# A two-group top-k search, logits mostly on VectorE, and an end stage in another order

## The chip, the cores and the metric

The kernel runs on one core of a Trainium2 chip. The core has five engines that run their own instruction streams and meet at semaphores: TensorE (PE, with its weight loads shown as PEld), VectorE (DVE), ScalarE (ACT), GpSimd (POOL) and SyncE (SP), which here only issues DMA transfers. The metric is the device time of one execution in microseconds (us); the kernel before is given as the median of three runs.

## The reference

The input is one sequence of 4096 tokens of width 256. Two layers follow each other, each with a residual and a LayerNorm around it:

```
x  = LN(H + Attn(H))      # linear attention, 16 heads, elu+1 features, own LayerNorm inside
logits = x @ Wr + br      # 8 experts
Sm = softmax(logits)
G, idx = top_k(Sm.T, 512) # every expert picks its 512 best tokens
mid = silu(x[idx] @ W_up[expert // 2] + b_up)      # width 682
y   = zeros.at[idx].add(G * (mid @ W_down + b_down))
out = LN(x + FFN)         # FFN = x-shaped y
```

So each expert chooses tokens (not the other way round); two experts share an up weight, and a token can be chosen by several experts or none. Ties have to be broken as top_k does, by the lower token number.

## The kernel before, in words

All is done in float32. Tokens lie in 32 tiles of 128; a block is four tiles. The program has these stages.

1. **Keys, queries and tokens.** The attention sums over all keys are built first. Then `tokens` walks over the tiles in a software pipeline: attention, projection, two LayerNorms, and `x` stored to two DRAM tables (`table`, from which experts gather, and `ysum`, into which they add). For each tile GpSimd makes the factors `rstd` (line 1248, a power of -1/2) and a shift. The eight logits of a token are not a matmul of `x` but are put together from pieces by `logit_rows` (lines 416 to 428, seven small operations on eight tiles, 64 elements a partition). GpSimd does it for tiles 0 to 7, 8 to 15 and 16 to 23, between the factors of two tiles; VectorE does tiles 24 to 31 when the pipeline has ended.
2. **Softmax and search.** The probabilities `prob` are transposed into 256 columns (`sv`), so that a partition holds one expert. For each expert the 512th largest value is found bit by bit: a round of `search` takes two bits of the float's pattern, so there are 15 rounds. In a round VectorE makes three candidate thresholds (`cand`, L955), counts with three instructions how many values reach each (`junk`, L959), TensorE sums the counts over partitions (L693), and VectorE keeps the largest candidate that still has 512 (L963, L966). Nothing else can start before: the chain VectorE, TensorE, VectorE is serial.
3. **Places.** From the threshold, VectorE works out each chosen token's place in its expert's list (L979 to L1011, some 14 operations of 256 columns). For each expert `spread` makes a one-hot matrix `hot` (L1027), TensorE multiplies it out to token numbers (`lists`, L708), `numbers` turns them into `idx`, and GpSimd gathers the rows (L1292).
4. **Experts.** For each expert TensorE transposes the gathered rows (L721), multiplies up (L734, 24 matmuls; ACT applies silu, L1190), makes the lists of the expert after the next (L708), transposes the next expert's rows, and multiplies down (L755, 48 matmuls). VectorE scales by the gate (L1059), GpSimd adds the rows into `ysum` (L1300). The experts 6 and 7 are not added by DMA: their rows are gathered back from `ysum` (`late_rows`, L1329), summed on VectorE (L1091), and normalised by themselves.
5. **End.** SyncE loads `ysum` back into `h_all` (L533, eight blocks), VectorE takes the moments of each block, GpSimd makes the factors (L1318 to L1324), ACT (tiles 0 to 23) and VectorE (24 to 31) normalise, SyncE stores (L537). Expert 6's rows are written back to `ysum` (L1342) so that expert 7 can gather them (L1329 again); the rows of 6 and then of 7 are scattered over the stored output (L1352), the first of these after all block stores have landed.

The buffers of the end stage (`y_late`, `o_late`, the statistics) lie in the memory of `heads`, so that name stands in the profile for them; `hot` and `mid` lie in `ht_all`. The order of the work is the order in which the code is written for each engine; no scheduler moves it. SyncE's loads of `h_all` wait for three things: `s_ybfree` (the adds of expert 5 have landed), `s_gat[1]`, and `s_ylate` (the first four gathers of `late_rows` have landed).

## Time and profile before

| what | value |
|---|---|
| median of 3 runs | 472.81 us (472.04 to 473.58) |
| the profiled execution's own time | 475.33 us |
| its span in the trace | 473.5 us |
| PE busy | 368.0 us (78%) |
| DVE busy | 214.3 us (45%) |
| POOL busy | 178.6 us (38%) |
| ACT busy | 146.7 us (31%) |

The profiled execution took 2.52 us longer than the median, and 1.83 us of it lie outside the span. Times in the rows below are counted from the span's start. The busy time of an engine is an average over stages of very different kinds: TensorE is busy throughout the experts and nearly idle in the search.

### The profile page before, as it was taken

To read this page: it belongs to the slowest core of one execution; us is meant where nothing else is said; L and a number is where in the kernel's file an instruction comes from. 1 tells how busy PE (TensorE), PEld (TensorE's weight loads), DVE (VectorE), ACT (ScalarE), POOL (GpSimd) and SP (SyncE) were. 2 spreads that over 40 slices of the span, in tenths; PEclk is the share of its full clock that TensorE was granted. 3 is DMA by queue.
4 is the path that set the end of the run, shared out by engine and by line. 5 is a ranking of instruction groups with operands and counts; after the bars stand their busy time and mean duration, and the time that the engine had idled before them with its cause. 6 is when DMAs were issued, how large, how long until landed. Compare 5 with 4: busy or idle time off the path is not lost.

```text
span 473.5 us, 5759 instructions
## 1 busy us (share of the span) xinstructions
PE 368.0 (78%) x1619; PEld 243.3 (51%) x1619; DVE 214.3 (45%) x681; ACT 146.7 (31%) x325; POOL 178.6 (38%) x280
## 2 busy tenths in 40 slices
PE   5899998879988840001369999999999999987830
PEld 3788875547776620000325647474756566552520
DVE  2555645667988767778630121213130301058220
ACT  1443323336766756000013030212112120318320
POOL 0000070003577882000360273735445362626753
PEclk9999998999999895555559999999999999998885
DMA  8834546100234334000030163423524262489531
GB/s 281 267 118 153 177 134 208 43 0 2 91 111 158 132 135 101 0 0 0 6 87 1 46 107 102 92 57 81 127 70 67 72 125 82 66 253 350 175 148 44
DMA packets 45512, 50.56 MB, mean 107 GB/s; under 512 B 8153, under 2 KB 38450, under 8 KB 45490
## 3 DMA queue, kind: packets, MB, share of 16 engines
q1 hardware_dynamic: 39538, 40.21, 26.0%
q0 software_dynamic: 5952, 10.10, 11.0%
q8 instruction: 9, 0.15, 0.1%
q14 instruction: 13, 0.11, 0.1%
HBM read 32.86 MB, written 17.43 MB: 106 GB/s over the span
## 4 chain that ended last, share of the span: by engine, by line
PE 59%; DVE 14%; POOL 10%; issue 6%; DMA 6%; ACT 2%; SPq 1%; POOLq 0%; DVEq 0%; ACTq 0%
PE ps L755 15%; PE ps L734 14%; PE ps L586 6%; PE ps L594 6%; PE ps L570 5%; DVE junk L959 4%; PE ps L708 3%; PE ps L670 3%; PE ps L657 3%; POOL rstd L1248 2%; DMA h_all<-ysum 2%; DMA out<-h_all 1%; POOL out L1352 1%; PE ps L721 1%; SPq L533 1%
## 5 line engine op out<-in xcount | busy, mean ns | idle before, releaser
L755 PE MATMUL ps<-wdn_s,ht_all 128*128 128x256 f32 (+1 forms) x384 | 97.1, 400 | 3.5 <-ACT ht_all L1190 2.0
L734 PE MATMUL ps<-xgt,wup_s 128*128 128x512 f32 (+1 forms) x192 | 90.1, 623 | 3.8 <-ACT ht_all L1190 2.5
L755 PEld LDWEIGHTS ps<-wdn_s,ht_all 128*128 128x128 f32 (+1 forms) x384 | 68.9, 192 | 30.0 <-issue 18.7
L1190 ACT ACTIVATE ht_all<-ps,bup_s 128x512 f32<-128x512 f32 (+1 forms) x48 | 32.9, 686 | 119.5 <-PE ps L734 119.3
L1292 POOL DMA_INDIRECT xg<-table,idx x32 | 34.1, 1066 | 92.0 <-DVE idx L1034 67.1
L1300 POOL DMA_INDIRECT ysum<-yb,idx_add x24 | 48.1, 2005 | 52.5 <-DVE idx_add L1050 39.1
L734 PEld LDWEIGHTS ps<-xgt,wup_s 128*128 128x128 f32 (+1 forms) x192 | 34.3, 186 | 55.1 <-issue 47.6
L1059 DVE TENSOR_SCALAR yb<-ps,gate 128x256 f32<-128x256 f32 x24 | 11.6, 484 | 62.8 <-PE ps L755 62.8
L570 PE MATMUL ps<-wqkv_s,heads 128*128 128x264 f32 x128 | 33.4, 409 | 7.1 <-DMA heads<-xt 5.2
L670 PE MATMUL ps<-wp_s,turned 128*128 128x264 f32 x128 | 35.1, 398 | 0.0
L570 PEld LDWEIGHTS ps<-wqkv_s,heads 128*128 128x128 f32 x128 | 25.8, 203 | 12.0 <-issue 7.4
L594 PE MATMUL ps<-ht_all,wqkv_s 128*128 128x512 f32 x64 | 31.7, 619 | 0.0
L586 PE MATMUL ps<-h_all,heads 128*128 128x258 f32 (+1 forms) x128 | 30.5, 383 | 0.0
L1032 DVE COPY idp<-ps 128x8 f32<-128x8 f32 x8 | 1.3, 166 | 64.6 <-PE ps L708 64.6
L1185 ACT COPY xgt<-ps 128x512 f32<-128x512 f32 x16 | 8.6, 590 | 67.5 <-PE ps L721 67.5
L657 PEld LDWEIGHTS ps<-kvk,qt 128*128 128x128 f32 x128 | 18.6, 193 | 16.6 <-issue 9.2
L693 PE MATMUL ps<-cnt,same 128*128 128x3 bf16 x15 | 2.8, 187 | 31.0 <-DVE junk L959 31.0
L586 PEld LDWEIGHTS ps<-h_all,heads 128*128 128x128 f32 x128 | 24.1, 190 | 4.4 <-DVE heads L793 0.8
L657 PE MATMUL ps<-kvk,qt 128*128 128x136 f32 x128 | 20.2, 286 | 7.8 <-DVE qt L835 6.2
L1248 POOL TENSOR_TENSOR rstd<-ve,cs 128x2 f32<-128x2 f32 (+1 forms) x34 | 26.2, 769 | 0.2
L670 PEld LDWEIGHTS ps<-wp_s,turned 128*128 128x128 f32 x128 | 22.7, 197 | 2.6
L708 PE MATMUL ps<-pay,ht_all 128*128 128x8 bf16 x256 | 16.9, 203 | 8.2 <-DVE ht_all L1027 8.2
(166 smaller groups left out, 508.9 us busy)
## 6 DMA issues: line engine op xcount, KB each, us to landing
wdn_s<-wdn SPq DMA_DIRECT2D x8, 640.0 KB
heads<-xt SPq DMA_DIRECT2D x8, 512.0 KB, 3.7
h_all<-x SPq DMA_DIRECT2D x8, 512.0 KB, 5.5
ht_all<-xtq SPq DMA_DIRECT2D x8, 512.0 KB, 3.6
table<-x SPq DMA_DIRECT2D x32, 128.0 KB, 1.7
ysum<-x SPq DMA_DIRECT2D x32, 128.0 KB, 1.8
...
```

Of the source, the lines that this page charges most:

```text
L570: mm = pe.matmul(ps[:, bank + u, 0:D + E], ht_ring[:, j // 2, c, at:at + P], wqkv_s[:, c, D:W_V], start=(c == 0), stop=(c == C - 1))
L586: mm = pe.matmul(ps[:, 2 + c, 0:HC], key[:, back % 4, u, c * P:(c + 1) * P], h_all[:, bass.ds(i * 8 + (2 * back + u), 1), :].rearrange("p ...
L594: mm = pe.matmul(ps[:, m, :], wqkv_s[:, c, m * P:(m + 1) * P], ht_all[:, c, bass.ds(n * BLK, BLK)], start=(c == 0), stop=(c == C - 1))
L657: mm = pe.matmul(ps[:, 2 + t % 2, c * (P + HH):(c + 1) * (P + HH)], qt[:, c, t * P:(t + 1) * P], kvk[:, c, :], start=True, stop=True)
L670: mm = pe.matmul(bank, turned[:, (t - 1) % TB, c, :], wp_s[:, c, :], start=False, stop=(c == C - 1))
L708: mm = pe.matmul(ps[:, 6, 0:2 * KT], hot[:, :, s], pay[:, s].rearrange("p w k -> p (w k)"), start=(s == 0), stop=(s == NT - 1))
L734: mm = pe.matmul(ps[0:width, f % 2, :], wup_s[:, c, f * P:f * P + width], xgt[:, c, :], start=(c == 0), stop=(c == C - 1))
L755: mm = pe.matmul(ps[:, bank, 0:D], mid[0:rows_, f, j * P:(j + 1) * P], wdn_s[0:rows_, f, :], start=(f == 0), stop=(f == FT - 1))
L1190: act.activation(mid[0:width, f, :], ps[0:width, f % 2, :], ACT.Silu, bias=bup_s[0:width, bass.ds(g, 1), f:f + 1].rearrange("p a f -> p (a ...
L1248: pool.tensor_tensor(rstd[:, tile, first:last], ve[:, t, first:last], cs[:, C_HALF:C_HALF + last - first], ALU.pow).then_inc(s_rs, 1)
L1292: pool.indirect_dma_start(out=xg[:, k, j, :], out_offset=None, in_=table[:, :], in_offset=bass.IndirectOffsetOnAxis(ap=idx[:, k, j:j + 1], ...
L1300: pool.indirect_dma_start(out=ysum[:, :], out_offset=bass.IndirectOffsetOnAxis(ap=idx_add[:, k, j:j + 1], axis=0), in_=yb[:, j, :], in_off ...
```

## The change

- **Logits.** GpSimd makes the logits of tiles 0 to 7 only; VectorE makes those of tiles 8 to 31 in one set of seven operations with 192 elements a partition, at the place where it made the last eight.
- **Search of the first four experts.** The eight experts are split in two groups of four. The values of a group fill 128 columns instead of 256. The first group is searched as before in 15 rounds of two bits, but two of the three counts are VectorE's and the third is ScalarE's (a Sign with an accumulated sum). The patterns are compared as whole numbers in float: first the upper 16 bits, then a key made of the lower 16. The next candidates come from one sum (`level`) and a prepared line (`ahead`) in place of a select and a maximum. Then `choose` makes the places of this group alone.
- **Search of the other four.** It has ten rounds of three bits (`guess` makes seven candidates and seven counts on VectorE, `count_second` sums them on TensorE, `settle` keeps one). Two rounds stand ahead of expert 0, the others inside the experts 0 and 1; the places and the list of expert 4 are made inside expert 2.
- **iotas.** The table that `hot` is compared with is made by GpSimd in the first stage, in memory of its own, and no longer by ScalarE after the softmax.
- **Loops.** The loops over experts are written out; token numbers of all eight experts are kept, so that the copies `idx_add` are gone.
- **End.** SyncE loads `h_all` as soon as `s_ybfree` allows; the two other waits are gone. VectorE takes the moments of three blocks ahead of expert 6's sums, and makes two of the four factor operations; GpSimd does the rest. TensorE's down product of expert 6 uses four banks, so that its last two no longer wait for VectorE. Factors of expert 6 are made ahead of the second `late_rows`; expert 7's rows are handled in two pairs, and normalised by VectorE.

The order of the instructions, first VectorE from the softmax into the search. `sv` and `sv_high` hold the values, `thr` the threshold so far. Before:

```order
L945 TENSOR_TENSOR prob<-lg,mx 128x256
L950 COPY sv<-ps 128x256
L952 COPY sv_high<-sv 128x256
L955 TENSOR_TENSOR cand<-thr,stp 128x3
L959 TENSOR_SCALAR junk,cnt<-sv_high,cand 128x256 x3
L963 SCALAR_TENSOR_TENSOR thr<-ps,cand 128x3
L966 TENSOR_REDUCE thr<-thr 128x1
```

The same place in the changed kernel; the values lie in the memory of `qrel`, the counts' unused output in that of `qexp`:

```order
L995 TENSOR_TENSOR prob<-lg,mx 128x128 x2
L1002 TENSOR_SCALAR qrel<-ps 128x128
L1004 CAST qrel<-qrel 128x128
L1009 TENSOR_SCALAR qexp,cnt<-qrel,stp 128x128 x2
L1034 TENSOR_SCALAR qrel<-ps 128x128
L1015 SCALAR_TENSOR_TENSOR ahead<-stp 128x5
L1018 SCALAR_TENSOR_TENSOR kept,level<-ps,stp 128x3
L1022 SCALAR_TENSOR_TENSOR cand<-stp,level,ahead 128x5
L1009 TENSOR_SCALAR qexp,cnt<-qrel,cand 128x128 x2
```

A round has gone from six VectorE instructions, three of them over 256 columns, to five, two of them over 128; `ahead` stands in front of the wait for TensorE.

Then TensorE from the places to the first expert's up product. `cs,place` is the transpose of the places, `pay,ht_all` a list, `cs,xg` the transposes of gathered rows. Before:

```order
L693 MATMUL ps<-cnt,same 128x3
L690 REGISTER_ALU
L690 COMPARE_AND_BRANCH
L695 MATMUL ps<-totals,same 128x1
L696 MATMUL ps<-totals,before 128x2
L699 MATMUL ps<-cs,place 128x128 x2
L708 MATMUL ps<-pay,ht_all 128x8 x64
L721 MATMUL ps<-cs,xg 128x128 x8
```

In the changed kernel, to the end of expert 0's up product:

```order
L731 MATMUL ps<-cs,place 128x128
L746 MATMUL ps<-pay,ht_all 128x8 x32
L736 MATMUL ps<-cnt,same 128x7 x2
L759 MATMUL ps<-cs,xg 128x128 x8
L746 MATMUL ps<-pay,ht_all 128x8 x32
L772 MATMUL ps<-xgt,wup_s 128x512 x8
L736 MATMUL ps<-cnt,same 128x7
L772 MATMUL ps<-xgt,wup_s 128x512 x2
L772 MATMUL ps<-xgt,wup_s 42x512 x2
L736 MATMUL ps<-cnt,same 128x7
L746 MATMUL ps<-pay,ht_all 128x8 x32
```

The list of expert 1 has moved behind the transposes of expert 0's rows, and two counts of the second group (`cnt,same 128x7`) now stand between the two lists and two more inside the up product.

The diff, cut to what the steps above speak of:

```diff
-                if tile >= 3 and (tile - 3) % CROWS == CROWS - 1 and tile - 2 < NT:
-                    logit_rows(pool, tile - 2 - CROWS, tile - 2)
+                if tile == CROWS + 2:
+                    logit_rows(pool, 0, CROWS)
...
-            logit_rows(dve, NT - CROWS, NT)
+            logit_rows(dve, CROWS, NT)
...
+            pool.tensor_copy(iotas[:], cs[:, C_IOTA:C_IOTA + P].unsqueeze(2).to_broadcast([P, P, NT])).then_inc(s_iotas, 1)
...
-            dve.tensor_tensor(prob[:], lg[:], mx[:].unsqueeze(2).to_broadcast(wide), ALU.mult).then_inc(s_prob, 1)
+            for h in range(2):
+                dve.tensor_tensor(prob[:, h], lg[:, :, EH * h:EH * (h + 1)], mx[:].unsqueeze(2).to_broadcast([P, NT, EH]),
+                                  ALU.mult).then_inc(s_prob, 1)
...
-            def search(r, values, out_):
-                dve.wait_ge(s_thr, r + 1)
-                dve.tensor_tensor(cand[:], thr[:, 0:1].bitcast(I32).to_broadcast([P, CAND]), stp[:, bass.ds(r * CAND, CAND)],
-                                  ALU.bitwise_or).then_inc(s_cand, 1)
...
+            def count(r, values, at):
+                for q in range(CAND - 1):
+                    last = dve.tensor_scalar(junk[:, q, :], values, at[:, 1 + q:2 + q], 0.0, ALU.is_ge, ALU.add,
                                              accum_out=cnt[:, q:q + 1])
                 last.then_inc(s_cnt, 1)
...
+            def step_on(r, line, at):
+                now = S_ROUND + 2 * LANES * line
+                dve.scalar_tensor_tensor(out=ahead[:], in0=stp[:, S_SIGN:S_SIGN + LANES], scalar=at[:, 0:1],
+                                         in1=stp[:, now + 3 * LANES:now + 4 * LANES], op0=ALU.mult, op1=ALU.add).then_inc(s_ahead, 1)
                 dve.wait_ge(s_tot, r + 1)
-                dve.scalar_tensor_tensor(out=thr[:, 1:1 + CAND], in0=ps[:, 1, 0:CAND], scalar=KSEL - 0.5,
-                                         in1=cand[:].bitcast(F32), op0=ALU.is_ge, op1=ALU.mult).then_inc(s_kept, 1)
-                dve.wait_ge(s_kept, r + 1)
-                dve.tensor_reduce(thr[:, 0:1], thr[:], AX.X, ALU.max).then_inc(s_thr, 1)
-
-
+                dve.scalar_tensor_tensor(out=kept[:], in0=ps[:, 1, 0:CAND], scalar=1.0, in1=stp[:, S_LIMIT:S_LIMIT + CAND],
+                                         op0=ALU.mult, op1=ALU.is_ge, accum_out=level[:]).then_inc(s_level, 1)
+                dve.wait_ge(s_ahead, r + 1)
+                dve.wait_ge(s_level, r + 1)
+                dve.scalar_tensor_tensor(out=cand[:], in0=stp[:, now:now + LANES], scalar=level[:, 0:1], in1=ahead[:],
+                                         op0=ALU.mult, op1=ALU.add).then_inc(s_cand, 1)
+                dve.wait_ge(s_cand, r + 1)
...
+            dve.tensor_scalar(over, high, cand[:, 0:1], ABOVE, ALU.is_gt, ALU.mult).then_inc(s_key_low, 1)
+            dve.wait_ge(s_low, 2)
+            dve.scalar_tensor_tensor(out=low_key, in0=high, scalar=cand[:, 0:1], in1=low,
+                                     op0=ALU.is_equal, op1=ALU.mult).then_inc(s_key_low, 1)
+            dve.wait_ge(s_key_low, 2)
+            dve.tensor_tensor(low_key, low_key, over, ALU.add).then_inc(s_key_low, 1)
+            dve.wait_ge(s_key_low, 3)
+
+            for r in range(HIGH, ROUNDS):
+                at = cand[:] if r > HIGH else start_of(HIGH + 1)
...
+            def guess(r):
+
+                dve.wait_ge(s_thr2, r + 1)
+                at = S_STEP2 + r * CAND2
+                dve.tensor_tensor(cand2[:], thr2[:, 0:1].bitcast(I32).to_broadcast([P, CAND2]), stp[:, at:at + CAND2].bitcast(I32),
+                                  ALU.bitwise_or).then_inc(s_cand2, 1)
+                dve.wait_ge(s_cand2, r + 1)
+                for q in range(CAND2):
+                    last = dve.tensor_scalar(junk2[:, q, :], sv2[:], cand2[:, q:q + 1].bitcast(F32), 0.0, ALU.is_ge, ALU.add,
+                                             accum_out=cnt2[:, q:q + 1])
+                last.then_inc(s_cnt2, 1)
+
+            def settle(r):
+
+                dve.wait_ge(s_tot2, r + 1)
+                dve.scalar_tensor_tensor(out=thr2[:, 1:1 + CAND2], in0=ps[:, 7, 0:CAND2], scalar=KSEL - 0.5,
+                                         in1=cand2[:].bitcast(F32), op0=ALU.is_ge, op1=ALU.mult).then_inc(s_kept2, 1)
+                dve.wait_ge(s_kept2, r + 1)
+                dve.tensor_reduce(thr2[:, 0:1], thr2[:], AX.X, ALU.max).then_inc(s_thr2, 1)
...
+            def expert(e):
+                if e == 2:
+                    dve.wait_ge(s_thr2, ROUNDS2 + 1)
+                    choose(1, sv2[:], thr2[:, 0:1])
+                    gates(e + 1)
+                    spread(e + 2)
+                else:
+                    spread(e + 2)
+                    if e < 2:
+                        for r in range(2 + 4 * e, 4 + 4 * e):
+                            guess(r)
+                            settle(r)
+                    numbers(e + 2)
+                    gates(e + 1)
 
                 dve.wait_ge(s_ybfree, e + 2)
                 for j in range(KT):
+                    if e < 2 and j % 2:
+                        guess(4 + 4 * e + j // 2)
                     dve.wait_ge(s_dmm, KT * e + (j + 1))
-                    dve.tensor_scalar(yb[:, j, :], ps[:, 4 + j % 2, 0:D], gate[:, k, j:j + 1], None, ALU.mult).then_inc(s_y, 1)
+                    dve.tensor_scalar(yb[:, j, :], ps[:, 4 + j % 2, 0:D], gate[:, e, j:j + 1], None, ALU.mult).then_inc(s_y, 1)
+                    if e == 2 and j == 0:
+                        numbers(e + 2)
+                    if e < 2 and j % 2:
+                        settle(4 + 4 * e + j // 2)
...
+                    act.activation(signs, high if r < HIGH else low_key, ACT.Sign, bias=at[:, LANES - 1:LANES],
+                                   accum_out=cnt[:, CAND - 1:CAND]).then_inc(s_sign, 1)
...
+                    if e < 2 and f in (3, FT - 1):
+                        count_second(2 + 4 * e + f // 4)
+                    if e == 2 and f == 1:
+                        totals_of(1)
+                    if e == 2 and f == 3:
+                        places_of(1)
+                if e + 2 < E and e != 2:
                     lists(e + 2)
                 if not last:
...
+                        pe.wait_ge(s_y, LATE * KT + (j + 3))
+                    elif e < LATE or j < 2:
+
+                        pe.wait_ge(s_y, e * KT + (j + 1))
                     else:
-                        bank = 4 + j % 2
-                    if not last or j < 2:
-
-                        pe.wait_ge(s_y, e * KT + (j + 1))
+
+                        pe.wait_ge(s_xt, C * E)
...
+                    if e < 2 and j % 2:
+                        count_second(4 + 4 * e + j // 2)
+                    if e == 2 and j == 0:
+                        lists(4)
 
             lists(0)
+            for r in range(2):
+                count_second(r)
+            turn(0)
             lists(1)
-            turn(0, 0, True)
...
             sp.wait_ge(s_ybfree, LATE + 2)
-            sp.wait_ge(s_gat[1], 16 * KT * G)
-            sp.wait_ge(s_ylate, 16 * KT)
...
+            for b in range(3):
+                block_moments(b)
             dve.wait_ge(s_add, 16 * KT * LATE)
             dve.wait_ge(s_ylate, 16 * KT)
-            late_sum(LATE, 0, yb)
-            for j in range(1, KT):
+            for j in range(KT):
                 late_sum(LATE, j, yb)
-                block_moments(j - 1)
-            block_moments(KT - 1)
-
-            for b in range(KT, NB):
+                if j % 2 == 0:
+                    block_moments(3 + j // 2)
+            for b in range(5, NB):
                 block_moments(b)
             dve.wait_ge(s_y, KT * (LATE + 1) + 2)
...
+            def factors(first, count, shifts=True):
 
                 at = slice(first, first + count)
-                pool.wait_ge(s_fmv, first + count)
-                pool.tensor_tensor(fve[:, at], fmv[:, at, 1], cs[:, C_EPS:C_EPS + count], ALU.add).then_inc(s_fve, count)
                 pool.wait_ge(s_fve, first + count)
                 pool.tensor_tensor(frs[:, at], fve[:, at], cs[:, C_HALF:C_HALF + count], ALU.pow).then_inc(s_frs, count)
-                pool.wait_ge(s_frs, first + count)
-                pool.tensor_tensor(fmr[:, at], fmv[:, at, 0], frs[:, at], ALU.mult).then_inc(s_fmr, count)
-                pool.wait_ge(s_fmr, first + count)
-                pool.tensor_tensor(fnm[:, at], fmr[:, at], cs[:, C_NEG:C_NEG + count], ALU.mult).then_inc(s_fnm, count)
+                if shifts:
+                    pool.wait_ge(s_fneg, first + count)
+                    pool.wait_ge(s_frs, first + count)
+                    pool.tensor_tensor(fnm[:, at], fneg[:, at], frs[:, at], ALU.mult).then_inc(s_fnm, count)
 
             def late_rows(k):
 
                 for j in range(KT):
...
-            factors(KT * TB, 2 * TB)
-            factors(KT * TB + 2 * TB, 2 * TB)
+            factors(4 * TB, 2 * TB)
+            factors(6 * TB, 2 * TB, False)
+            factors(NT, KT)
             pool.wait_ge(s_into, 16 * KT)
             late_rows(1)
-            factors(NT, KT)
-
-            def late_out(k, j):
-                pool.wait_ge(s_fin, NT - 2 * TB + KT * k + j + 1)
-                pool.indirect_dma_start(out=out[:, :], out_offset=bass.IndirectOffsetOnAxis(ap=idx[:, k, j:j + 1], axis=0),
-                                        in_=o_late[:, k, j, :], in_offset=None).then_inc(s_late, 16)
-
 
             pool.wait_ge(s_out, 16 * NB)
             for j in range(KT):
-                late_out(0, j)
-            factors(NT + KT, KT)
+                pool.wait_ge(s_fin, NT - 2 * TB + j + 1)
+                pool.indirect_dma_start(out=out[:, :], out_offset=bass.IndirectOffsetOnAxis(ap=idx[:, LATE, j:j + 1], axis=0),
+                                        in_=o_late[:, 0, j, :], in_offset=None).then_inc(s_late, 16)
+            for pair in range(KT // 2):
+                factors(NT + KT + 2 * pair, 2, False)
             pool.wait_ge(s_late, 16 * KT)
```

## Rows read from the trace of the kernel before

**Rows 1.** The page, part 4: chain that ended last, share of span by engine.

```profile
PE 59%; DVE 14%; POOL 10%; issue 6%; DMA 6%; ACT 2%; SPq 1%; POOLq 0%; DVEq 0%; ACTq 0%
```

**Rows 2.** Windows: length, PE, PEld, DVE, ACT, POOL busy, PEclk, DMA, GB/s.

```profile
226.30:243.50 17.20, 6.75 (x72) 4.98 (x72) 8.38 (x18) 1.07 (x2) 8.83 (x7) 0.50 0.18 49
243.50:409.80 166.30, 166.27 (x704) 98.28 (x705) 31.14 (x69) 35.30 (x54) 73.38 (x49) 0.98 0.37 78
```

**Rows 3.** Timeline of POOL in the token pipeline: start, length, engine, line, operation.

```profile
149.64 0.69 POOL L1248 TENSOR_TENSOR rstd<-ve,cs 128x2 f32<-128x2 f32 x1
150.66 0.32 POOL L416 TENSOR_TENSOR lm<-z,kr 128x64 f32<-128x64 f32 x1
...
153.80 0.70 POOL L1248 TENSOR_TENSOR rstd<-ve,cs 128x2 f32<-128x2 f32 x1
...
164.42 0.88 POOL L1248 TENSOR_TENSOR rstd<-ve,cs 128x2 f32<-128x2 f32 x1
...
169.17 0.70 POOL L1248 TENSOR_TENSOR rstd<-ve,cs 128x2 f32<-128x2 f32 x1
```

**Rows 4.** Timeline of VectorE: one logit operation, and one of 256 elements.

```profile
180.26 0.22 DVE L418 TENSOR_TENSOR lm<-lm,rstd 128x64 f32<-128x64 f32 x1
...
182.26 0.43 DVE L937 TENSOR_TENSOR prob<-lg,mx 128x256 f32<-128x256 f32 x1
```

**Rows 5.** Timeline: a round of the search, and the first operation behind the last.

```profile
185.89 0.15 DVE L955 TENSOR_TENSOR cand<-thr,stp 128x3 int32<-128x3 int32 x1
186.08 0.48 DVE L959 TENSOR_SCALAR_CACHE_REDUCE junk<-sv_high,cand 128x256 bf16<-128x256 bf16 x1
...
186.48 0.47 DVE L959 TENSOR_SCALAR_CACHE_REDUCE junk<-sv_high,cand 128x256 bf16<-128x256 bf16 x1
...
187.42 0.18 PE L693 MATMUL ps<-cnt,same 128*128 128x3 bf16 x1 [2.24 <-DVE junk L959]
187.65 0.16 DVE L963 SCALAR_TENSOR_TENSOR thr<-ps,cand 128x3 f32<-128x3 f32 x1 [0.28 <-PE ps L693]
...
188.03 0.16 DVE L955 TENSOR_TENSOR cand<-thr,stp 128x3 int32<-128x3 int32 x1
...
219.39 0.48 DVE L979 TENSOR_SCALAR_CACHE_REDUCE above<-sv,thr 128x256 f32<-128x256 f32 x1
```

**Rows 6.** Timeline of VectorE: the first operation behind the places.

```profile
226.32 0.29 DVE L1021 TENSOR_TENSOR eq<-four_f,cs 128x128 f32<-128x128 f32 x1 [0.15 <-DVE four_f L1011]
```

**Rows 7.** Groups of ACT by form: busy us, mean ns, idle before.

```profile
L1160 ACT ACTIVATE x<-us,shift,rstd 128x256 f32<-128x256 f32 x32 | 19.4, 607 | 10.0 <-POOL shift L1253 9.8
...
L1152 ACT ACTIVATION_READ_ACCUMULATOR squares<-ps 128x1 f32 x32 | 6.3, 195 | 0.0
```

**Rows 8.** Timeline of PE: the first expert's up product.

```profile
243.53 13.27 PE L734 MATMUL ps<-xgt,wup_s 128*128 128x512 f32 x24 [1.35 <-ACT xgt L1185]
```

**Rows 9.** The chain that ended last, experts 1 and 2: start, length, what.

```profile
271.54 10.62 PE ps L734 x24
282.17 2.07 PE ps L708 x32
...
285.17 11.73 PE ps L755 x48
```

**Rows 10.** Timeline of the end stage, POOL and SyncE's queue.

```profile
410.09 1.02 POOL L1329 DMA_INDIRECT heads<-ysum,idx  x1 [3.14 <-POOLq L1312]
...
416.75 7.07 SPq L533 DMA_DIRECT2D h_all<-ysum  x8
...
433.37 1.04 POOL L1342 DMA_INDIRECT ysum<-yb,idx  x1 [2.71 <-DMA h_all<-ysum]
...
444.22 1.06 POOL L1329 DMA_INDIRECT heads<-ysum,idx  x1 [0.48 <-issue]
...
462.16 1.03 POOL L1352 DMA_INDIRECT out<-heads,idx  x1 [1.42 <-ACT heads L1209]
```

**Rows 11.** The chain that ended last, the last block store.

```profile
446.61 6.87 DMA out<-h_all
```

472 lines of the change are left out of this document (261 added, 211 removed).

## The prediction

> **What bounds the kernel now.** I read the chain of waits first [rows 1]: TensorE has 59% of it, VectorE 14%, GpSimd 10%, transfers 6%. So there are stretches with different limits, and each edit has to be priced in its own. The windows show the experts [rows 2]: TensorE is busy 166.27 of 166.30 us there, so nothing can be gained in them, and whatever TensorE gets added is paid in full. The other three stretches are serial. In the token pipeline GpSimd makes a `rstd` every 1.52 us (10.62 us for seven tiles from 153.80 to 164.42 [rows 3]), and each set of logits holds up the next one. In the search a round runs cand, counts, TensorE, keep, cand [rows 5], with no other engine at work. In the end stage the loads of `h_all`, a scatter, a gather and the stores follow one another [rows 10, 11].
>
> **The change part by part.** The sum is made against the profiled execution (475.33 us); the median of the runs shown is 2.52 us lower, and I take the same difference off it.
>
> *Logits.* The sets for tiles 8 to 15 and 16 to 23 leave GpSimd. The `rstd` before and behind them are 4.16 us apart (149.64 to 153.80) and 4.75 us (164.42 to 169.17), against 1.52 for an ordinary tile: 2.64 + 3.23 = 5.87 us [rows 3]. The pipeline ran at 1.52 us ahead of and behind the holes, it never caught up, so I count all of it. VectorE's set grows from 64 to 192 elements: an operation of 64 took 0.22 us, one of 256 0.43 [rows 4], so 1.1 ns an element, 0.14 us more for each of seven: +1.0. Net -4.9. If VectorE, which has its own 1.5 us of work a tile, holds the pipeline below GpSimd's rate, half of the gain remains (-2); that is the one bound, -5.9 the other.
>
> *iotas.* The 128x4096 conversion moves to GpSimd's first stage, where that engine waits for tens of microseconds before its next work; ScalarE is freed after the softmax. Cost nothing; without this cover it would be a few microseconds ahead of the tokens.
>
> *Search of the first group.* From 185.89 to 219.39 there are 15 rounds, 33.5 us [rows 5]. A round now: 0.19 from cand to the first count, 0.40 from count to count, TensorE's sum 1.34 after the first count starts, VectorE again 0.23 later, and 0.38 from there to the next cand, 2.14 in all. After: width 128 takes 0.14 off a count, so they follow at 0.26. The start stays 0.19; with two counts TensorE starts 0.26 plus the tail of the last one (1.34 - 0.80 - 0.14 = 0.40), so 0.66 after the first; its answer 0.23; `level` with an accumulator and `cand` I put at 0.30, a little under the 0.38 of the two instructions they replace. `ahead` (five elements) lies in the wait for TensorE. That is 1.38 a round, 20.7 for 15. The change of key between the halves adds three dependent operations of 128 columns at some 0.3 (0.9), and the two making `low` some 0.4 more than the wait hides. 22.0 in place of 33.5: -11.5. Bounds: if the width saves nothing, 0.28 a round more, -7.3; if a count's time halves with its width, -13.
>
> ScalarE's count must end before VectorE's two. No row shows a Sign over 128 columns. The nearest with pointers for bias and scale is 0.607 us at 256 columns, and the accumulator read behind it 0.195 [rows 7]; 128 columns and one pointer fewer should bring it to some 0.5 to 0.6, against 0.66 for VectorE's counts, so I put it beside them at nothing. The row itself as upper bound, 0.80 plus a hand-over of 0.05, is 0.19 longer than VectorE's way: +2.8 over 15 rounds. The Trainium skill ("ScalarE: Activation LUTs", section on rules for kernel authors) gives about 0.3 us for an ACTIVATE with a pointer as bias and 0.83 ns an element. By it the row would be 0.51 and is longer; a Sign of 128 would be 0.41 by that estimate, and the sum would not change.
>
> *Softmax's end and places.* Three operations and a transpose ahead of the search work on half the width: -0.5. The places ran from 219.39 to 226.32 [rows 5, 6], 6.93 us with 14 operations of 256 columns; each loses 0.14, one of two transposes goes: -2.0 (bounds -1.2 and -3).
>
> *Ahead of the first expert.* The list of expert 1 now stands behind the transposes of expert 0's rows. A list takes 2.07 us [rows 9]; TensorE was idle 1.35 there waiting for ScalarE's copies [rows 8], so +0.7. The first up product took 13.27 us, later ones 10.62 [rows 8, 9], with the granted clock at 0.50 before it [rows 2]: if 2 us of list start TensorE earlier, part of the 2.65 comes back. I keep +0.7, with -1 as the other bound. The two rounds of the second search lie beside the gathers, which take longer than they do.
>
> *Experts 0 to 2.* TensorE gets 8 counts, 2 totals and a transpose. A matmul of a list costs 2.07/32 = 0.065 us in a stream, a lone one from its start to VectorE 0.23 [rows 5]; I take 0.15 for each, +1.6 (0.7 to 2.5), as long as VectorE is in time. A round of `guess` is 0.19 + 6 x 0.26 + 0.40 = 2.15 us to the sum, then 0.23 and 0.38: 2.8. The up product leaves 10.62/3 = 3.5 us between its two counts, so 0.7 is spare. In the down product `guess` stands between two scalings; a quarter of it is 11.73/4 = 2.93 us [rows 9], a scaling of 256 elements some 0.43 [rows 4], so the margin is only some 0.3. Queued behind a late count are the rest of the product and ScalarE's silu. The places of the second group lie beside the up product of expert 2. Upper bound with 128 columns as slow as 256: each round 0.98 longer, some 0.5 us of stall at each of 8, +4.
>
> *End.* SyncE's loads start when the adds of expert 5 land, which also starts GpSimd's late gather at 410.09, and no longer at 416.75 [rows 10]: 6.7 us earlier. What follows is a chain: loads, scatter at 433.37, second late gather at 444.22, the last store landing at 453.48, expert 7's scatter at 462.16. The loads now share the transfer engines with the late gather (0.5 of 4.7 MB, in 16.6 us from 416.75 to 433.37: 1.8 us if all is paid); VectorE's moments grow by two small operations a block, GpSimd's lose two. Four fewer factor operations between the two last scatters gain about a microsecond. I take -6.0. Bounds: nothing, if the stores take it back, and -9. TensorE's last two products for expert 6 no longer wait; they are not in this chain.
>
> Sum: -4.9 - 11.5 - 0.5 - 2.0 + 0.7 + 1.6 - 6.0 = -22.6. 475.33 - 22.6 = 452.7, and on the scale of the medians 472.81 - 22.6 = **450.2 us**.
>
> **Rivals.**
> *A: the end stage gives nothing.* Loads, first stores, the weights of expert 7 and both gathers share the transfer engines; if these are full, an earlier start only stretches the loads. For it: the last store took 6.87 us from its issue [rows 11], with other transfers beside it. Against: between 410.09 and 416.75 only the four gathers are issued [rows 10]. 450.2 + 6 = 456.2.
> *B: narrower operations are not faster.* A count over 128 columns costs what one over 256 does: +4.2 in the search, +1.9 for the places, +4 of stalls: 460.3. Against: 0.22 to 0.43 us between 64 and 256 elements [rows 4].
> *C: ScalarE's count ends last* in each round, +2.8: 453.0. For it the 0.607 us [rows 7].
> *D: the waits inside the experts cost TensorE its clock; slower.* Place: the 8 counts of the second search. If VectorE is late there by 2 us each time and the product behind starts at the lower clock, each costs 2 + 2.65 us (the first expert's excess at the clock of 0.50 [rows 2, 8, 9]). From five such stalls on, the 22.6 us are gone; with all eight it is 450.2 + 37 = 487. Against: the rounds are 0.7 us shorter than their gaps, so 2 us late needs a round twice as long as worked out.
>
> **How the numbers follow.** Forecast 0.60, A 0.16, B 0.07, C 0.12, D 0.05. The forecast's own bounds (search -1.5 to +4, logits -1 to +3, end -3 to +3, the rest 2) taken together as independent give some 5 us to either side, a little more upward. The range 443 to 459 us holds nearly all of the forecast, A and C, and leaves B and D out. About 0.3% (1.4 us) is what a measurement of this kernel can tell from no change; only D reaches 471 or more: faster 0.94, same 0.02, slower 0.04.
>
> **What would show it.** After the change: `rstd` of the last 16 tiles evenly 1.5 us apart; 15 rounds of 1.3 to 1.5 us in which TensorE is released by VectorE and not by ScalarE (C if by ScalarE); seven counts 0.26 us apart (B if 0.40); up products of 10.6 to 10.9 us in experts 1 and 2 with no idle time ahead of the small counts, and no fall of the granted clock (D); loads of `h_all` issued beside the first late gather, and the last scatter some 6 us nearer to the loads' old start (A if not). I am wrong as a whole if the experts' stretch grows by more than 5 us, or if the search keeps more than 28.

## The result, and the profile after

The changed kernel took 448.07 us (median of 4 runs, 446.81 to 448.97) beside 472.97 us before: a ratio of 0.947, 95% interval 0.944 to 0.951. The forecast was 450.2 us, with 443 to 459 as its range. The profiled execution took 448.76 us (span 446.9) against 475.33 us (473.5): 26.6 us less in the spans, 24.9 in the medians. In two later series of six executions each the same kernel stood at 445.37 (0.941, 0.938 to 0.944) and 444.64 us (0.939, 0.936 to 0.942); why it spreads is told below. One execution of the third series, 451.38 us, counts as slow and is not in its ratio.

The spans, cut at events that both traces have (0.69 us from the last `rstd` to VectorE's set, the same in both, is left out):

| stretch | before | after | difference | forecast |
|---|---|---|---|---|
| start to GpSimd's `rstd` at 149.64 before, 150.94 after | 149.64 | 150.94 | +1.3 | 0 |
| from there to the last `rstd` | 29.67 | 23.95 | -5.7 | -5.9 |
| VectorE's last logit set | 1.81 | 2.74 | +0.9 | +1.0 |
| maximum to the search's first operation | 4.08 | 3.66 | -0.4 | -0.5 |
| search of the first group | 33.5 | 22.52 | -11.0 | -11.5 |
| places | 6.93 | 4.90 | -2.0 | -2.0 |
| lists (first comparison, `eq`) to the first up product | 17.21 | 16.41 | -0.8 | +0.7 |
| experts to the landing of expert 5's adds | 165.6 | 166.8 | +1.2 | +1.6 |
| end | 64.4 | 54.3 | -10.1 | -6.0 |

The chain's shares, part 4 of the page, have moved little [rows 1]: TensorE 61%, VectorE 16%, GpSimd 9%; only the transfers went from 6% to 3%.

Timeline after, token stage: GpSimd's `rstd`, VectorE's set of 192 elements, the maximum.

```profile
150.94 0.69 POOL L1383 TENSOR_TENSOR rstd<-ve,cs 128x2 f32<-128x2 f32 x1
...
152.58 0.88 POOL L1383 TENSOR_TENSOR rstd<-ve,cs 128x2 f32<-128x2 f32 x1
...
164.57 0.88 POOL L1383 TENSOR_TENSOR rstd<-ve,cs 128x2 f32<-128x2 f32 x1
...
166.07 0.88 POOL L1383 TENSOR_TENSOR rstd<-ve,cs 128x2 f32<-128x2 f32 x1
...
175.58 0.36 DVE L456 TENSOR_TENSOR lm<-z,kr 128x192 f32<-128x192 f32 x1 [1.16 <-POOL rstd L1383]
...
178.32 0.42 DVE L984 TENSOR_REDUCE mx<-lg 128x32 f32<-128x256 f32 x1 [0.15 <-DVEq L470]
```

The holes of 4.16 and 4.75 us [rows 3] are gone: the tiles follow at 1.49 to 1.64 us up to the one at 172.06, the last two at 1.71 and 1.12. An operation of 192 elements takes 0.36 where 64 took 0.22 [rows 4].

Timeline after, one round of the search and its end, which answers to [rows 5]:

```profile
188.92 0.23 DVE L1022 SCALAR_TENSOR_TENSOR cand<-stp,level,ahead 128x5 f32<-128x5 f32 x1
189.18 0.34 DVE L1009 TENSOR_SCALAR_CACHE_REDUCE qexp<-qrel,cand 128x128 f32<-128x128 f32 x1
...
189.45 0.34 DVE L1009 TENSOR_SCALAR_CACHE_REDUCE qexp<-qrel,cand 128x128 f32<-128x128 f32 x1
...
189.18 0.40 ACT L1319 ACTIVATE qrel<-qrel,cand 128x128 f32<-128x128 f32 x1 [0.94 <-DVE cand L1022]
189.49 0.19 ACT L1319 ACTIVATION_READ_ACCUMULATOR qrel<-qrel,cand 128x1 bf16 x1
...
189.86 0.19 PE L719 MATMUL ps<-cnt,same 128*128 128x3 bf16 x1 [1.25 <-DVE qexp L1009]
...
190.09 0.16 DVE L1018 SCALAR_TENSOR_TENSOR kept<-ps,stp 128x3 f32<-128x3 f32 x1
...
190.36 0.23 DVE L1022 SCALAR_TENSOR_TENSOR cand<-stp,level,ahead 128x5 f32<-128x5 f32 x1
...
204.50 0.35 DVE L1056 TENSOR_SCALAR_CACHE_REDUCE above<-qrel,cand 128x128 f32<-128x128 f32 x1
```

From cand to cand it is 1.44 us instead of 2.14. ScalarE's count is done at 189.68 (189.49 + 0.19), VectorE's second, with the read of its accumulator, at 189.80; TensorE names VectorE as what it waited for. That decides against rival C, by a margin of 0.12 us, and 0.27 from count to count against B.

Timeline after, from the lists to the first up product [rows 8]: the first gather's instruction, the list of expert 1, the first 16 of the 24 matmuls of the up product.

```profile
215.23 1.23 POOL L1429 DMA_INDIRECT xg<-table,idx  x1 [39.24 <-DVE idx L1132]
...
223.84 2.10 PE L746 MATMUL ps<-pay,ht_all 128*128 128x8 bf16 x32 [1.05 <-DVE ht_all L1125]
225.81 9.58 PE L772 MATMUL ps<-xgt,wup_s 128*128 128x512 f32 x16
```

The same gather's instruction before, and VectorE's compare inside which it began:

```profile
232.44 2.29 DVE L1027 TENSOR_TENSOR ht_all<-part_f,heads 128x4096 bf16<-128x4096 bf16 x1
232.71 3.10 POOL L1292 DMA_INDIRECT xg<-table,idx  x1 [52.44 <-DVE idx L1034]
```

After 225.81 TensorE has no idle time through the experts (198.19 of 198.19 us to 424), also not ahead of the eight small counts: no trace of rival D.

Timeline after, the end stage, which answers to [rows 10]:

```profile
392.71 7.70 SPq L564 DMA_DIRECT2D h_all<-ysum  x8
...
393.46 1.02 POOL L1461 DMA_INDIRECT heads<-ysum,idx  x1 [3.07 <-POOLq L1446]
...
403.28 0.48 DVE L1208 SCALAR_TENSOR_TENSOR yb<-ps,gate,heads 128x256 f32<-128x256 f32 x1 [0.60 <-issue]
...
409.62 1.05 POOL L1474 DMA_INDIRECT ysum<-yb,idx  x1 [2.48 <-DVE yb L1208]
...
428.66 1.00 POOL L1485 DMA_INDIRECT out<-heads,idx  x1 [3.71 <-DMA out<-h_all]
...
435.50 1.03 POOL L1492 DMA_INDIRECT out<-heads,idx  x1 [0.43 <-DVE heads L1216]
```

From the landing of expert 5's adds (0.07 us ahead of the loads) the first scatter comes 17.0 us later (24.2 before), the last group of scatters 42.9 later (53.0). Before, the first scatter waited for the landing of the loads [rows 10]; now it waits for VectorE's last sum. TensorE waits nowhere in this stage; before it waited three times, 5.95 us in all, the first two here:

```profile
417.30 3.05 PE L755 MATMUL ps<-wdn_s,ht_all 128*128 128x256 f32 x12 [1.53 <-DVE yb L1091]
...
429.43 8.96 PE L734 MATMUL ps<-xgt,wup_s 128*128 128x512 f32 x16 [2.46 <-ACT ht_all L1190]
```

**Why one program spreads over 5 us** (443.43 to 448.97). Windows after, columns as in [rows 2]:

```profile
84.00:88.00 4.00, 4.00 (x10) 2.15 (x9) 1.51 (x7) 1.26 (x2) 0.00 (x0) 0.57 0.35 122
...
294.00:299.00 5.00, 5.00 (x40) 4.37 (x41) 0.81 (x3) 0.00 (x0) 1.47 (x2) 0.66 0.04 9
```

The same program in its third series:

```profile
74.00:78.00 4.00, 4.00 (x10) 1.73 (x9) 0.95 (x5) 0.66 (x2) 0.00 (x0) 0.61 0.48 167
84.00:88.00 4.00, 3.95 (x18) 2.31 (x17) 1.85 (x7) 1.84 (x3) 0.00 (x0) 1.00 0.01 3
294.00:299.00 5.00, 5.00 (x22) 3.36 (x21) 0.52 (x2) 0.00 (x0) 3.81 (x4) 1.00 0.28 74
```

TensorE's granted clock falls to 0.50, the lower of its two levels, for some 3.4 us at a time while the engine is busy, in one execution at 84 and 296 us, in another at 74 only. Ahead of the falls at 296 and 74 it had been busy without a gap (5.00 of 5.00 us from 290, 3.50 of 3.50 from 70), ahead of the one at 84 for half of the time (1.95 of 4.00 from 80). In the attention part ScalarE copies the queries in blocks (128x512); from one to the third behind it, 10.18 us in a profile without a fall, it is 11.87 with one: 1.7 us each. From the lists' first comparison to the start of expert 5's last add it is 179.4 us in the first profile with its fall at 296, 177.5 and 177.1 in the two others. A hold of 1.66 us in the first stage, which comes and goes as well, is shown under run 8. So whole times within some 3 us of each other say little here, and the experiments below are read by stretches first. What sets the falls off no run shows.

### The profile page after: what moved, and what is told of

It reads as the page before. It is cut to its first block, busy times and chain, and to the rows that moved or that the text cites. A ratio compares the mean times of both kernels' runs of the same rounds, so it can differ in the third digit from the quotient of the medians.

```text
span 446.9 us, 5591 instructions
## 1 busy us (share of the span) xinstructions
PE 363.9 (81%) x1631; PEld 241.4 (54%) x1631; DVE 238.9 (53%) x882; ACT 148.5 (33%) x350; POOL 165.7 (37%) x250
## 4 chain that ended last, share of the span: by engine, by line
PE 61%; DVE 16%; POOL 9%; issue 6%; DMA 3%; ACT 1%; POOLq 0%; SPq 0%; DVEq 0%; ACTq 0%
PE ps L801 16%; PE ps L772 15%; PE ps L621 6%; PE ps L613 6%; PE ps L597 5%; PE ps L746 4%; POOL rstd L1383 3%; PE ps L684 3%; PE ps L697 3%; DVE qexp L1009 2%; DMA out<-h_all 1%; PE ps L759 1%; DMA heads<-ysum,idx 1%; POOL ysum L1436 1%; DVE ht_all L1125 1%
## 5 line engine op out<-in xcount | busy, mean ns | idle before, releaser
L772 PE MATMUL ps<-xgt,wup_s 128*128 128x512 f32 (+1 forms) x192 | 88.4, 613 | 0.0
L1429 POOL DMA_INDIRECT xg<-table,idx x32 | 32.4, 1012 | 93.3 <-DVE idx L1132 55.5
L1436 POOL DMA_INDIRECT ysum<-yb,idx x24 | 40.6, 1690 | 48.1 <-DVE yb L1163 42.6
L697 PE MATMUL ps<-wp_s,turned 128*128 128x264 f32 x128 | 33.7, 385 | 0.0
L1383 POOL TENSOR_TENSOR rstd<-ve,cs 128x2 f32<-128x2 f32 (+1 forms) x34 | 28.2, 829 | 0.2
L1255 ACT ACTIVATE heads<-heads 128x512 f32<-128x512 f32 x16 | 10.1, 630 | 42.0 <-DVE heads L834 42.0
L697 PEld LDWEIGHTS ps<-wp_s,turned 128*128 128x128 f32 x128 | 21.8, 189 | 2.4
L1378 POOL TENSOR_TENSOR ve<-mv,cs 128x2 f32<-128x2 f32 (+1 forms) x34 | 6.8, 201 | 43.6 <-ACT z L1279 39.0
L1264 ACT ACTIVATE qrel<-ps,bq_s 128x512 f32<-128x512 f32 x16 | 11.0, 688 | 31.8 <-PE ps L621 31.8
```

The lines of the kernel that those rows point to most:

```text
L697: mm = pe.matmul(bank, turned[:, (t - 1) % TB, c, :], wp_s[:, c, :], start=False, stop=(c == C - 1))
L772: mm = pe.matmul(ps[0:width, f % 2, :], wup_s[:, c, f * P:f * P + width], xgt[:, c, :], start=(c == 0), stop=(c == C - 1))
L1383: pool.tensor_tensor(rstd[:, tile, first:last], ve[:, t, first:last], cs[:, C_HALF:C_HALF + last - first], ALU.pow).then_inc(s_rs, 1)
L1429: pool.indirect_dma_start(out=xg[:, e % 2, j, :], out_offset=None, in_=table[:, :], in_offset=bass.IndirectOffsetOnAxis(ap=idx[:, e, j:j + ...
L1436: pool.indirect_dma_start(out=ysum[:, :], out_offset=bass.IndirectOffsetOnAxis(ap=idx[:, e, j:j + 1], axis=0), in_=yb[:, j, :], in_offset= ...
```

## The experiments

"Beside" means the changed kernel measured together with the run (445.37 or 444.64 us); the runs 1, 2, 3 and 8 had only the kernel before beside them (474.65 us).

**1. The logits back on GpSimd.**

```diff
-                if tile == CROWS + 2:
-                    logit_rows(pool, 0, CROWS)
+                if tile >= 3 and (tile - 3) % CROWS == CROWS - 1 and tile - 2 < NT:
+                    logit_rows(pool, tile - 2 - CROWS, tile - 2)
...
-            logit_rows(dve, CROWS, NT)
+            logit_rows(dve, NT - CROWS, NT)
```

> The changed kernel with GpSimd making the logits of tiles 0 to 23 in three sets, as before, and VectorE those of the last 8. Theory (the gain of the token stage is GpSimd's two sets between the rstd, less the wider set on VectorE): the holes between the rstd come back, +5.7 us, and the last set on VectorE is 0.93 us shorter: +4.8 us against the changed kernel, 452.9. Rival (the pace of the tiles is set by something else, and the rstd would be as even with the sets on GpSimd): +0 to -0.9, 447.2 to 448.1.

Measured: 450.43 us, ratio 0.952 (0.949 to 0.955). GpSimd's timeline in this run has the hole again:

```profile
149.16 0.69 POOL L1383 TENSOR_TENSOR rstd<-ve,cs 128x2 f32<-128x2 f32 x1
...
153.30 0.70 POOL L1383 TENSOR_TENSOR rstd<-ve,cs 128x2 f32<-128x2 f32 x1
```

From the first `rstd` to the first count it is 75.9 us, against 71.35: +4.6, as the theory has it (+4.8). The whole time of the profiled execution, 449.61 us, shows only 0.9 of it, since there the stretch ahead of the tokens was 1.8 us shorter and the experts, without a fall of the clock, 2.3.

**2. No count on ScalarE.**

```diff
-                for q in range(CAND - 1):
+                for q in range(CAND):
...
-                pe.wait_ge(s_sign, r + 1)
...
```

ScalarE's loop of Signs goes with them.

> The changed kernel with all three counts of a search round on VectorE, and none on ScalarE. Theory (VectorE's second count ends last in a round, 0.12 us behind ScalarE's): each of the 15 rounds grows by one count of 0.27 us: 22.5 us become 26.6, +4.0, the time 452.1. Rival (ScalarE's count, with its read of the accumulator, or the product's wait for it, ends last): less than +2 us, 448 to 450.

Measured: 453.02 us, ratio 0.956 (0.954 to 0.959); the search took 26.51 us against 22.52, +4.0. TensorE's sums are 1.70 apart instead of 1.44:

```profile
186.46 0.19 PE L718 MATMUL ps<-cnt,same 128*128 128x3 bf16 x1 [1.52 <-DVE qexp L1008]
188.16 0.19 PE L718 MATMUL ps<-cnt,same 128*128 128x3 bf16 x1 [1.52 <-DVE qexp L1008]
```

So ScalarE's count lies wholly beside VectorE's.

**3. The early loads undone.**

```diff
             sp.wait_ge(s_ybfree, LATE + 2)
+            sp.wait_ge(s_gat[1], 16 * KT * G)
+            sp.wait_ge(s_ylate, 16 * KT)
```

> The changed kernel with SyncE's two waits back ahead of the end's loads of the residual rows, so that the loads go out when the late gather has landed. Theory (at the end 7.3 of the 10.1 us are the earlier loads): the loads are issued some 7.5 us behind the landing of expert 5's sums again, the first scatter of the end starts 7 us later, and the time is 454.5 to 455.5. Rival (the loads only overlap with other transfers, and the last scatter or the expert's tail sets the end): +0 to +2, 448 to 450.

Measured: 454.44 us, ratio 0.959 (0.957 to 0.962). From the start of expert 5's last add to the end of the span it is 65.5 us, against 58.1: +7.4. GpSimd's, SyncE's and TensorE's timelines:

```profile
389.52 1.02 POOL L1463 DMA_INDIRECT heads<-ysum,idx  x1 [3.07 <-POOLq L1448]
...
396.16 6.74 SPq L566 DMA_DIRECT2D h_all<-ysum  x8
...
410.25 9.84 PE L774 MATMUL ps<-xgt,wup_s 128*128 128x512 f32 x16 [4.84 <-ACT ht_all L1333]
```

The size is as expected; but it doesn't come by the transfers alone. VectorE still takes three blocks' moments first and now waits for these blocks, so ScalarE works on their rows from 403.62 to 409.6, ahead of expert 7's silu; TensorE waits 4.84 us for it inside expert 7's up product, and its clock falls to 0.50 (6.8 us in 408 to 416).

**4. Two banks for expert 6's down product.**

```diff
-            return (4, 5, 2, 3)[j] if e >= LATE else 4 + j % 2
+            return (4, 5, 2, 3)[j] if e == E - 1 else 4 + j % 2
...
```

TensorE's waits for the banks change with it.

> The changed kernel with expert 6's down product in two banks, as before, so that TensorE waits for VectorE's copies there. Theory (expert 6's product isn't in the chain of the end, which runs over the loads, VectorE's adds and GpSimd's scatters): within 0.5 us of the changed kernel. Rival (the freed banks are part of the end's 10 us): +1 to +3 us, and the first scatter of expert 7 as much later.

Measured: 452.77 us, ratio 0.956 (0.952 to 0.959), 7.4 us above the changed kernel beside it; the end is 66.7 us long, against 58.4. Both numbers expected were wrong, the theory's by all of it; the rival had the direction. TensorE's timeline:

```profile
399.91 10.47 PE L795 MATMUL ps<-wdn_s,ht_all 128*128 128x256 f32 x24 [4.14 <-DVE yb L1202]
```

TensorE is idle 4.14 us until VectorE's first sum, and does the second half of the product at the lower clock (10.47 us, where the first half took 5.93). The chain that ended last runs here from the late gather over that sum, this product and expert 7's up product to ScalarE's rows and the stores.

**5. VectorE's old order, without and with the banks.** The first of these two has four banks:

```diff
-            for b in range(3):
-                block_moments(b)
             dve.wait_ge(s_add, 16 * KT * LATE)
             dve.wait_ge(s_ylate, 16 * KT)
-            for j in range(KT):
+            late_sum(LATE, 0, yb)
+            for j in range(1, KT):
                 late_sum(LATE, j, yb)
-                if j % 2 == 0:
-                    block_moments(3 + j // 2)
-            for b in range(5, NB):
+                block_moments(j - 1)
+            for b in range(KT - 1, NB):
                 block_moments(b)
```

> The changed kernel with four banks and early loads, but VectorE's order of before, no block's moments ahead of expert 6's first sum. Theory (the three blocks fill the 6.5 us in which VectorE waits for the late gather; without them its 20 us of moments and sums run from 403.3 to 423 instead of 416.9 in the changed kernel's times): the last store lands 4 to 6 us later and the time grows by as much, 450 to 453. Rival (the stores are held by the transfers, and the moments' order is hidden): within 1 us.

Measured: 455.0 us, ratio 0.961 (0.958 to 0.964), 10.4 us above the changed kernel beside it; the end 66.7 us against 58.4. VectorE's first sum waits for the late gather, 9.87 us behind its issue at 389.79, where it was 6.67 before (from 410.09 [rows 10] to VectorE's first sum at 416.76). In run 3, with the loads behind the gather, the loads that wait for it go out 6.64 us behind its issue (389.52 to 396.16): the earlier loads do slow that gather. TensorE then waits for ScalarE, whose queue has the late blocks' rows ahead of its work for expert 7:

```profile
399.66 0.88 DVE L1208 SCALAR_TENSOR_TENSOR yb<-ps,gate,heads 128x256 f32<-128x256 f32 x2 [20.39 <-DMA heads<-ysum,idx]
```

```profile
411.31 9.46 PE L772 MATMUL ps<-xgt,wup_s 128*128 128x512 f32 x16 [5.63 <-ACT ht_all L1329]
```

The direction is the theory's; the size, 8.2 us in the end stage and 10.4 in the whole, is about twice its 4 to 6: the wait of TensorE was not in it. The second run has the old order and two banks (the edits of 4 and 5 together), so that the early loads stand almost alone:

> The changed kernel with two parts of its end as before: expert 6's down product in two banks, and VectorE's order (each of expert 6's sums ahead of a block's moments); the early loads and everything else stay. Theory (with two banks TensorE waits for the first sum, and that one waits for the late gather, which lands 14.5 us behind expert 5's last add whatever VectorE does; the product's second half then starts late and at a granted clock of 0.50): TensorE idle for about 4 us again, 7 to 10 us above the changed kernel, 452 to 456. Rival (the wait comes from the three blocks of moments that stand ahead of the sums in the run with two banks): TensorE idle under 2 us, within 3 us of the changed kernel.

Measured: 459.38 us, ratio 0.968 (0.965 to 0.972), 14.7 above the changed kernel beside it, and above the range expected. The end is 70.2 us long in its profile (the slowest of the four executions, 462.78 us): longer than the 68.1 of the kernel before. TensorE's timeline has both waits, the one that was expected and ScalarE's behind it:

```profile
405.74 8.20 PE L795 MATMUL ps<-wdn_s,ht_all 128*128 128x256 f32 x24 [4.08 <-DVE yb L1202]
...
420.58 8.85 PE L772 MATMUL ps<-xgt,wup_s 128*128 128x512 f32 x16 [3.01 <-ACT ht_all L1323]
```

**6. Expert 7 in one piece.**

```diff
-            for pair in range(KT // 2):
-                factors(NT + KT + 2 * pair, 2, False)
+            factors(NT + KT, KT, False)
```

and VectorE's four sums ahead of all four moments.

> The changed kernel with expert 7's sums, moments and factors in one piece of four tiles instead of two pairs. Theory (the tail behind the last scatter's data lost 1.6 us by the pairs): +0.7 to +1.6 us, all of it behind expert 6's last scatter, which stays at 39.8 to 43.8 us behind expert 5's last add. Rival (the last scatters are held by GpSimd's own queue of scatters, 1.28 us apart, and the pairs are hidden): within 0.3 us.

Measured: 446.29 us, ratio 0.942 (0.940 to 0.944), against 445.37 beside it: not told apart. From expert 6's first scatter to the end it is 18.58 us, and 18.18 to 18.24 in the three profiles of the changed kernel: the pairs are worth 0.4 us, under the theory's 0.7.

**7. Expert 1's compare back beside the first gather.**

```diff
+            spread(1)
             dve.wait_ge(s_svmm, 2)
...
                 guess(r)
                 settle(r)
-            spread(1)
+            numbers(1)
             gates(0)
-            numbers(1)
```

and on TensorE `lists(1)` ahead of the two counts.

> The changed kernel with expert 1's one-hot compare on VectorE and its list on TensorE put back ahead of the second search of the next experts, so that the compare runs beside the first gather on GpSimd. Theory (of the 0.66 us that the stage ahead of the first expert gained, most is the first gather's instruction, 1.23 us instead of 3.10, since no two-input operation of VectorE runs beside it): the instruction takes about 3 us again, the stage from the first comparison to the first up product, 16.4 in the changed kernel, becomes 17 to 18.3, and the time grows by 0.5 to 1.9. Rival (the gather's length has another reason, and the list that now makes TensorE wait 1.05 us is what costs): the instruction stays at 1.2, the stage shrinks by up to 1 us.

Measured: 447.48 us, ratio 0.944 (0.941 to 0.948), against 445.37 beside it; the intervals overlap. The stage to the first up product took 16.99 us, against 16.46 beside it. The first gather stayed short, since it began ahead of the compare; the second, which began inside it, took 1.84. GpSimd's, VectorE's and TensorE's timelines:

```profile
215.39 1.32 POOL L1429 DMA_INDIRECT xg<-table,idx  x1 [39.24 <-DVE idx L1132]
217.01 1.84 POOL L1429 DMA_INDIRECT xg<-table,idx  x1 [0.30 <-issue]
```

```profile
215.73 2.28 DVE L1125 TENSOR_TENSOR ht_all<-part_f,iotas 128x4096 bf16<-128x4096 bf16 x1
```

```profile
223.30 0.19 PE L736 MATMUL ps<-cnt,same 128*128 128x7 bf16 x1 [2.65 <-DVE junk L1102]
223.35 1.95 PE L759 MATMUL ps<-cs,xg 128*128 128x128 f32 x8
```

But the 0.5 us don't come from the gathers: the eight transposes run in one piece and wait for none of them. They stand behind the second count on TensorE, which comes 13.78 us behind the lists' first comparison (10.86 beside it), because the compare now stands ahead of VectorE's two rounds. The theory had the size, from a cause that the trace doesn't show; the rival had the gather's length right and the sign wrong.

**8. The conversion of the patterns on ScalarE.**

```diff
+            act.copy(iotas[:], cs[:, C_IOTA:C_IOTA + P].unsqueeze(2).to_broadcast([P, P, NT])).then_inc(s_iotas, 1)
...
-            pool.tensor_copy(iotas[:], cs[:, C_IOTA:C_IOTA + P].unsqueeze(2).to_broadcast([P, P, NT])).then_inc(s_iotas, 1)
```

> The changed kernel with one edit: the conversion of the comparison patterns (128x4096) is made on ScalarE, behind the weights' conversions, instead of on GpSimd. Theory (the 3.59 us conversion on GpSimd holds VectorE's first heads operation, which took 4.03 us instead of 0.68, and TensorE waited 1.40 us for it): that operation is back at about 0.7 us, the rstd of the tiles lie 1.3 to 1.7 us earlier, and the whole is 1.3 to 1.7 us below the changed kernel's 448.1, at 446.4 to 446.8. Rival (the start is later for another reason, the larger table of constants that is loaded there): the first rstd stays at 110.6 and the time at 448.1. A third outcome, ScalarE's conversion in the way of its copies of the keys: 449 to 451.

The profile of the changed kernel that this rests on, first stage (`heads<-heads` has both operands in on-chip memory, SBUF):

```profile
19.16 3.59 POOL L1404 CAST iotas<-cs 128x4096 bf16<-128x4096 f32 x1
...
19.27 4.03 DVE L842 SCALAR_TENSOR_TENSOR heads<-heads 128x512 f32<-128x512 f32 x1
...
23.47 1.79 PE L613 MATMUL ps<-h_all,heads 128*128 x7 [1.40 <-DVE heads L842]
```

Measured: 445.39 us, ratio 0.938 (0.936 to 0.941). VectorE's operation took 0.68, so the hold is gone. The interval lies below that of the changed kernel's first series, but overlaps those of the changed kernel's later series, so no gain is shown in the whole; the profiled execution had two falls of the clock ahead of the tokens (at 73 and 83), and its first `rstd` came at 110.18, only 0.45 earlier.

**9. The changed kernel again, twice.**

> The changed kernel unchanged, as the measure for the small differences of the runs beside it. Theory (what differs between profiled runs of one program is when TensorE's granted clock falls to 0.5 for some 3.4 us outside the selection, 1.7 us each, and whether GpSimd's conversion starts ahead of VectorE's heads operation, 1.3 us): 446 to 450, and in the profile the same lengths as before from the first count to the first up product (43.8) and from expert 5's last add to the end (58.1), each within 0.5. Rival (the stages themselves vary): lengths that differ by over 1 us.

> The changed kernel unchanged, beside the runs of this call: 444 to 449, and in the profile the same stage lengths as in its other two profiles within 0.5 us, apart from the stretches in which the granted clock falls.

Measured: 445.37 (443.43 to 448.84) and 444.64 us (444.12 to 451.38); the first lies 0.6 below the range expected, the second inside its own. From the first count to the first up product it was 43.9 and 43.8 us against 43.8, from expert 5's last add to the end 58.4 and 58.4 against 58.1: the stages repeat. In both, GpSimd's conversion began 0.02 us behind VectorE's operation and not 0.11 ahead. The first of them:

```profile
19.02 4.12 POOL L1404 CAST iotas<-cs 128x4096 bf16<-128x4096 f32 x1
```

```profile
19.00 0.68 DVE L842 SCALAR_TENSOR_TENSOR heads<-heads 128x512 f32<-128x512 f32 x1
```

**10. Expert 1's list inside expert 0's up product**, together with the edit of 8.

```diff
+                    if e == 0 and f == 0:
+                        lists(1)
...
             turn(0)
-            lists(1)
```

> The changed kernel with two edits: the comparison patterns are converted on ScalarE, as in an earlier run, and TensorE makes expert 1's list behind the first column block of expert 0's up product instead of ahead of it. Theory (TensorE's 1.05 us of waiting for VectorE's one-hot compare ahead of that list is filled, and the hold of 1.66 us on VectorE in the first stage can't occur): 1 us shorter from the first comparison to the end of the up product, and 1.0 to 2.7 us below the changed kernel beside it. Rival (the counts inside the up product then wait for VectorE, which has 6.1 us of work between the list and the first of them): no gain, or up to 1 us slower than with the first edit alone.

Measured: 448.38 us, ratio 0.947 (0.944 to 0.950), against 444.64 beside it: slower. The first up product began 14.64 us behind the lists' first comparison at 205.95 (16.36 in the profile beside it), but the count at its end came 30.8 behind that comparison (28.9 beside it, 29.5 in run 8, which has the other edit alone). TensorE:

```profile
220.59 3.75 PE L772 MATMUL ps<-xgt,wup_s 128*128 128x512 f32 x4 [1.21 <-issue]
224.14 1.96 PE L746 MATMUL ps<-pay,ht_all 128*128 128x8 bf16 x32
...
236.73 0.18 PE L736 MATMUL ps<-cnt,same 128*128 128x7 bf16 x1
```

```profile
220.60:229.50 8.90, 8.90 (x40) 4.61 (x41) 3.30 (x7) 0.69 (x1) 2.43 (x2) 0.50 0.05 15
```

No count waited, so it isn't the rival's reason. The clock stayed at 0.50 for 8.9 us behind the start of the first up product, with the list's small products among them; in the run beside it that was some 3.7 us, in run 8 4.8. This stretch explains 1.3 to 1.9 of the 3.7 us; where the rest was lost no stretch shows, and that the small products held the clock down is argued from one run.

No version measured is clearly faster than the changed kernel.

## Why the prediction was right, and where it wasn't

- **Bound by serial stretches, each priced in its own:** right for the most part. Six of the nine stretches came within 0.6 us, one of them by chance (the experts).
- **Logits, -4.9:** -4.8. The pipeline did run at GpSimd's pace and never caught up; run 1 gives it back.
- **Search, -11.5:** -11.0; a round 1.44 instead of 1.38. TensorE's waits and run 2 show that C's mechanism is absent. A Sign took 0.40 us, its read 0.19, so "some 0.5 to 0.6" was right. By the Trainium skill ("ScalarE: Activation LUTs", rules for kernel authors) the Sign would be 0.41, and the trace agrees.
- **Softmax's end and places:** -0.4 and -2.0, as forecast.
- **"iotas ... Cost nothing":** failed as a step. I looked for cover on GpSimd and not at who runs beside it. In seven profiles of kernels that keep the conversion it began 0.03 to 0.22 us ahead of VectorE's `heads` operation, which then took 3.9 to 4.1 us; in four it began 0.02 to 0.13 behind, and the operation took 0.68 or 0.73. Held, ScalarE's first copy of queries comes 57.0 to 57.2 us behind its first `heads` copy, not held 55.4 to 55.5: 1.66 us. The Trainium skill has this as a rule ("SBUF — State Buffer", section on the two separate sides): VectorE and GpSimd share a pair of ports, and between a VectorE operation with two inputs in SBUF and a GpSimd operation that reads SBUF, whichever starts first keeps the pair for its whole instruction. The trace agrees: `heads<-heads` ended at 23.30, 0.55 us behind the conversion (22.75).
- **Ahead of the first expert, +0.7:** -0.8, by two misses of opposite sign. The list is paid and waits 1.05 us for VectorE's one-hot compare besides: from the last transpose's end to the up product 3.02 us, 1.35 before, +1.7 in place of +0.7. But the transposes end 2.5 us earlier behind the lists' first comparison (13.39 in place of 15.86); 1.9 of that is the first gather's instruction, 1.23 us and not the 3.10 of before, when it began inside VectorE's compare of 2.29 (232.44). I had not priced that overlap. The way to the up product now runs over VectorE's two rounds and the compare behind them, and run 7, which puts the compare ahead of the rounds, loses its 0.5 us there and not by a gather.
- **Experts, +1.6:** +1.2 in the profile, but with one fall of the clock in it; the profiles without one are some 2 us shorter there. The term was mis-sized: a down product with two counts takes 11.89 us beside 11.83 without, expert 1's up product with two 10.75 beside 10.63, expert 2's with the totals and the transpose 10.85, so the small products cost some 0.6 us in all and not 1.6. That the profile came near the forecast is luck.
- **End, -6.0:** -10.1, outside my own bounds of 0 to -9. The first scatter came 7.2 us nearer to the landing of expert 5's adds, expert 6's group of scatters 1.3 nearer to that, expert 7's another 1.6. The step that failed reads "TensorE's last two products for expert 6 no longer wait; they are not in this chain", and the same holds for VectorE's order, which I counted as "two small operations a block". I made the earlier start of the loads the whole cause, 6.7 us. The runs show that it isn't one by itself: undoing the loads alone loses 7.4 us of the stage, the order or the banks alone some 8, most of the 10 each time, and with the loads almost alone the end was 2.1 us longer than before. The loads slow the late gather to 9.9 us; the three blocks of moments fill that time on VectorE and keep ScalarE early enough for expert 7; the banks let TensorE go on meanwhile. Without any one of them TensorE waits 4 to 6 us (7.1 in two waits without both) and then works at the lower clock. Rival A's contention exists (6.67 to 9.87 us), but it was covered. The smaller parts of the end (factors on VectorE, the pairs) were tried only in the pairs, 0.4 us; the order or the banks alone on the kernel before were not tried.
- **D:** absent; no wait at the counts.

The total came out 2 us below the forecast, or 5 to 6 in the later series: the end gave 4 more than worked out and the stage ahead of the first expert 1.5, the start took back 1.3. That the range held in spite of the end is owed to its width and in part to these opposite misses.
